# First layer of a fused network: the qkv product goes first in TensorE's step, bias additions move to other steps, the opening gets one more readerless product

## What was changed

GpSimd sets the matrix of ones before the identity, and TensorE's opening multiplies ones by ones as soon as they are set: eight such products instead of seven, and one more behind the transposes of the first quarter of x. Nothing reads their results. In TensorE's loop the product of block s+1 becomes the first work of step s in all steps; before, it stood behind the numerator, the transpose of the output, the context and the transpose of q, except in step 0. The four bias additions move from GpSimd's steps 2, 3, 4 and 5 to its steps 0, 4, 8 and 10.

```diff
--- before.py
+++ after.py
@@ -406,6 +406,7 @@
 
 
         BURST = (2, 4, 5, 7)
+        BIAS_AT = (0, 4, 8, 10)
 
         def normalised(layer, c):
             return 2 * (NC * layer + c + 1)
@@ -548,10 +549,10 @@
                 pool.wait_ge(s_pool, n[0])
 
 
+            g.memset(ones[:], 1.0).then_inc(s_const, 1)
             link(g.memset(ident[:], 0.0))
             g.affine_select(out=ident[:], in_=ident[:], compare_op=ALU.not_equal, fill=1.0, base=0,
                             pattern=[[-1, P]], channel_multiplier=1).then_inc(s_const, 1)
-            g.memset(ones[:], 1.0).then_inc(s_const, 1)
             g.memset(qkv[:, :, 384:400], 1.0).then_inc(s_ones, 1)
             link(g.memset(mask144[:], 1.0))
             m1 = mask144[:, 0:P].rearrange("p (h e) -> p h e", e=HDIM0)
@@ -638,10 +639,10 @@
                     t = slice(2 * b, 2 * b + 2)
                     pool.wait_ge(s_onum, b + 1)
                     g.tensor_tensor(o0[:, t, :], o0[:, t, :], qkv[:, t, 0:P], ALU.add).then_inc(s_o0, 1)
-                if 2 <= s < 2 + NC:
-                    if s == 2:
+                if s in BIAS_AT:
+                    if s == BIAS_AT[0]:
                         pool.wait_ge(s_bp, 16)
-                    add_bias(0, s - 2, 0)
+                    add_bias(0, BIAS_AT.index(s), 0)
                 if s in (8, 11, 12, 14):
                     ln_rstd(0, (s - 8) // 2)
 
@@ -1662,11 +1663,13 @@
                 for _ in range(times):
                     te.matmul(ps[:, bank, :], ident[:], wT[:, 0:BANK], start=True, stop=True)
 
+            pe.wait_ge(s_const, 1)
+            for _ in range(8):
+                te.matmul(ps[:, 7, 0:P], ones[:], ones[:], start=True, stop=True)
             pe.wait_ge(s_const, 2)
-            for _ in range(7):
-                te.matmul(ps[:, 7, 0:P], ident[:], ones[:], start=True, stop=True)
             weights_in(0)
             x_transpose(0, 0)
+            te.matmul(ps[:, 7, 0:P], ones[:], ones[:], start=True, stop=True)
 
             pe.wait_ge(s_ones, 1)
             def qkv_product(b):
@@ -1683,8 +1686,8 @@
             qkv_product(0)
             keep_clock(2)
             for s in range(BATCH + 6):
-                if s == 0:
-                    qkv_product(1)
+                if s + 1 < BATCH:
+                    qkv_product(s + 1)
                 if s + 1 < NC:
                     x_transpose(0, s + 1)
                 if 3 <= s < BATCH + 3:
@@ -1722,8 +1725,6 @@
                     for i in range(2):
                         mm = te.transpose(ps[:, 7, P * i:P * (i + 1)], qkv[:, 2 * b + i, 0:P], ident[:])
                     mm.then_inc(s_qtp, 1)
-                if 0 < s < BATCH - 1:
-                    qkv_product(s + 1)
                 if s >= BATCH:
                     for k in (2 * (s - BATCH) + 1, 2 * (s - BATCH) + 2):
                         if k < len(wgroups):
```

## The program it belongs to

```python
q, k, v = (x @ W.T + b for W, b in ((Wq, bq), (Wk, bk), (Wv, bv)))   # 16 heads of 8
q = softmax(q, axis=-1); k = softmax(k, axis=-1)                     # over the 8 of a head
D_inv = 1.0 / (q * k.sum(tokens)).sum(-1)
context = einsum('bhnd,bhnv->bhdv', k, v)
out = einsum('bhqd,bhdv->bhqv', q, context) * D_inv + q
x = layernorm(x + out @ Wp.T + bp)
# then ffn0, attention 1, MoE, SSM, ternary layer, SSD, channel mix: each with its layer norm
```

## The kernel as it stood

| what | measured |
|---|---|
| median of 3 runs | 489.07 us (488.45 to 489.94) |
| profiled execution | 491.02 us, with a span of 489.3 us |
| busy share of the span, TensorE, VectorE, ScalarE, GpSimd | 92%, 64%, 44%, 41% |
| busy from 24 to 32 us: TensorE, VectorE, ScalarE, GpSimd | 6.34, 6.66, 1.80, 7.32 of 8.00 us |
| the bias additions of this layer (L587) | start at 21.39, 24.95, 29.66, 33.64 us, 1.27 or 1.28 us each |
| x transposes of the first quarter (L1644) | 5.78 to 6.84 us |
| xT copied out of PSUM (L790), first time | 6.87 to 7.47 us |
| first work of the next layer on TensorE (L1760) | 54.08 us |

### Its profile

The page is one execution under the profiler, slowest core; times in us unless marked ns, Lnnn a source line. Parts: engine busy times, 40 slices in busy tenths (PEclk is TensorE's granted clock), DMA queues, the critical chain, the costliest instruction groups (busy, mean ns, idle before and its releaser), DMA issues.

```text
span 489.3 us, 7368 instructions
## 1 busy us (share of the span) xinstructions
PE 448.5 (92%) x2539; PEld 323.6 (66%) x2539; DVE 313.2 (64%) x844; ACT 216.2 (44%) x428; POOL 199.3 (41%) x236
## 2 busy tenths in 40 slices
PE   7778899899999999999999999889889989999892
PEld 5447578667787676666666679568456646767672
DVE  1788815289989863333333216889696979977685
ACT  2324642696535356333333223001773963563435
POOL 3696498101108592000000003476760326875524
PEclk9999999999999999999999999989899999999998
DMA  6940000400000000222222000000000000000002
GB/s 127 287 90 1 2 1 1 125 2 1 1 1 1 1 0 1 63 63 62 62 63 62 2 0 1 1 0 3 0 1 0 1 1 0 2 0 2 1 0 86
DMA packets 24812, 13.70 MB, mean 28 GB/s; under 512 B 7100, under 2 KB 24392, under 8 KB 24776
## 3 DMA queue, kind: packets, MB, share of 16 engines
q1 hardware_dynamic: 24776, 13.24, 10.3%
HBM read 12.18 MB, written 1.05 MB: 27 GB/s over the span
## 4 chain that ended last, share of the span: by engine, by line
PE 66%; DVE 15%; POOL 6%; ACT 6%; issue 5%; POOLq 0%; ACTq 0%; DVEq 0%
PE ps L1966 7%; PE ps L1928 5%; PE ps L1970 5%; PE ps L1901 4%; PE ps L1806 3%; DVE arena_b L1487 3%; PE ps L1767 3%; PE ps L1760 3%; PE ps L2015 3%; PE ps L1824 3%; PE ps L1814 3%; PE ps L1644 2%; PE ps L2166 2%; PE ps L1679 2%; DVE bn L1187 2%
## 5 line engine op out<-in xcount | busy, mean ns | idle before, releaser
L604 POOL TENSOR_SCALAR rstd<-mv 128x4 f32<-128x4 f32 x32 | 7.9, 246 | 199.9 <-issue 106.4
L1388 DVE TENSOR_TENSOR arena_a<-ps,arena_b 128x320 f32<-128x320 f32 (+1 forms) x64 | 31.4, 491 | 67.9 <-PE ps L1970 53.5
L960 ACT ACTIVATE arena_b<-ps 128x320 f32<-128x320 f32 (+1 forms) x64 | 27.9, 436 | 58.9 <-PE ps L1966 58.9
L1966 PE MATMUL ps<-arena_b,arena_a 128*128 128x320 f32 x128 | 46.4, 444 | 2.0 <-DVE arena_a L1388 1.0
L1195 DVE TENSOR_SCALAR x_tok<-x_tok,mv,rstd 128x128 f32<-128x128 f32 x76 | 29.2, 446 | 13.2 <-POOL rstd L607 12.5
L607 POOL TENSOR_TENSOR rstd<-rstd,mhalf 128x4 f32<-128x4 f32 x32 | 34.8, 1089 | 2.7
L1966 PEld LDWEIGHTS ps<-arena_b,arena_a 128*128 128x128 f32 x128 | 22.8, 189 | 16.7 <-issue 8.1
L1185 DVE TENSOR_TENSOR x_tok<-ps,x_tok 128x512 f32<-128x512 f32 x20 | 13.7, 683 | 31.4 <-PE ps L1767 15.1
L1970 PE MATMUL ps<-arena_b,arena_a 128*128 128x320 f32 x96 | 33.7, 432 | 0.0
L1290 DVE SCALAR_TENSOR_TENSOR arena_a<-arena_a 128x128 f32<-128x128 f32 x126 | 33.4, 347 | 0.0
L1187 DVE BATCH_NORM_STATS2 bn<-x_tok 128x6 f32<-128x128 f32 x128 | 27.9, 281 | 1.1
(11 more groups left out here) (289 smaller groups left out, 1083.7 us busy)
## 6 DMA issues: line engine op xcount, KB each, us to landing
arena_a<-in_L_ffn_w SPq DMA_DIRECT2D x16, 192.0 KB, 2.8
arena_a<-in_L_ffn_w SPq DMA_DIRECT2D x8, 224.0 KB, 2.4
x_tok<-in_L_attn_x SPq DMA_DIRECT2D x4, 256.0 KB, 6.7
arena_a<-in_L_ffn_w SPq DMA_DIRECT2D x32, 32.0 KB, 2.5
out<-x_tok SPq DMA_DIRECT2D x4, 256.0 KB, 2.3
arena_a<-in_L_ffn_w SPq DMA_DIRECT2D x2, 256.0 KB, 6.6
arena_a<-in_L_attn_W_q SPq DMA_DIRECT2D x1, 512.0 KB, 5.2
arena_a<-in_L_attn_W_k SPq DMA_DIRECT2D x1, 512.0 KB, 6.6
```

What stands on the lines that cost most here:

```text
L960: a.activation(esil[dst, n % 2, :], ps[src, 4 + n % 2, 0:HALF_SLOTS], ACT.Silu).then_inc(s_sil, 1)
L1388: v.tensor_tensor(eh[r, e % 2, j, HALF_SLOTS * hb:HALF_SLOTS * (hb + 1)], ps[r, (6 if full else 4) + m % 2, 0:HALF_SLOTS], esil[r, m % 2, ...
L1966: te.matmul(ps[:, 4 + n % 2, 0:HALF_SLOTS], ew13[e % 2][:, at:at + P], rhs, start=True, stop=True).then_inc(s_eh1, 1)
```

## A guess before measuring

The chain of waits behind the first 54 us was taken as mostly TensorE, with its clock the main gain in the opening. Minus 1.9 us (opening) and plus 1.9 us (loop) cancel: 489.0 us, range 487.1 to 491.0.

## Timing with the edit

The edit cost 0.77% of the run time.

The changed kernel takes 493.05 us (median of 5 runs, 492.07 to 494.94) against 489.07 us of the kernel before (5 runs, 487.75 to 490.77): ratio 1.0077, 95% interval 1.0053 to 1.0101. It is slower. The forecast of 489.0 us and its range up to 491.0 us missed. The profiled execution took 492.26 us, with a span of 490.5 us. In what follows an evacuation is VectorE's copy of a product out of PSUM, with the bias added.

A forecast was written before the change was run, and what follows sets the result against it.

The forecast's parts named there:

- The biases in steps 8 and 10 fit gaps of GpSimd: Late loop steps: the bias additions moved to steps 8 and 10 fit GpSimd's gaps; no loss was counted for them.
- the tail only passes the loop's shift on: Behind the last evacuation: the tail passes on the loop's plus 1.9 us.
- The new opening saves 1.9 us: Opening: readerless products start about 0.7 us earlier, first product likelier than not at full rate, minus 1.9 us in all.
- the old gap of 0.73 us: Opening: TensorE's idle time just before the first product, most of which the earlier readerless products were to fill.
- 1.44 and 0.4 us: Opening: minus 1.44 us for the first product at full rate, about 0.4 us less for two readerless products behind it.
- 490.8: Whole kernel: the time in us forecast if TensorE's clock does not rise earlier.
- The product in front makes a step a single chain of 4.6 us: Loop: evacuation 0.96, product 1.46, numerator to context 1.68, mask and division about 0.5; plus 1.9 us at the last evacuation.
- GpSimd, full with the bias, held the old loop: Old loop: evacuations 3.98 us apart with GpSimd full because of the 1.28 us bias; moving the biases gives little.
- A shift of the first 54 us goes to the end about whole: Behind the first 54 us: waits are mostly TensorE's, so a shift of that stretch reaches the end about whole.

## Looking back

### Why the prediction was wrong

The main cause of the loss is the bias addition that the change put into GpSimd's step 10. It runs over VectorE's normalisation of the first quarter of x and stretches it from 1.95 to 2.92 us; TensorE waits 2.17 us instead of 1.19 for what follows, its granted clock falls (0.86 from 48 to 60 us, 1.00 before: between the levels of 2.4 and 1.2 GHz, part of the stretch lies at the lower one), and the transposes and the projection of the layer take 4.23 us instead of 2.96. With the additions in steps 0, 3, 4 and 8, so that none is left in step 10, the kernel took 490.58 us instead of 493.05, and its ratio to the kernel before was 1.0023 (0.9995 to 1.0051) instead of 1.0077 (1.0053 to 1.0101). With all four back in their old steps it took 490.54 us. Three variants that kept the addition in step 10 (TensorE's wait filled, the product's order put back, the opening put back) took 492.20, 492.75 and 493.46 us.

Point by point, with a second profile of the kernel before (489.79 us, near its median of 489.84 us over 31 runs) as the measure. There the next layer starts on TensorE at 52.30 us, in the changed kernel at 56.21: 3.91 us later.

- **"The biases in steps 8 and 10 fit gaps of GpSimd", and the tail only passes the loop's shift on: wrong for step 10, and the step that cost most.** The addition does fit in time, but a gap of GpSimd is not free for VectorE. The tail from the last evacuation (VectorE's copy of the last product out of PSUM) to the next layer grew from 17.86 us (34.44 to 52.30) to 20.09 us (36.12 to 56.21), by 2.23 us: 0.97 us for the normalisation, 1.27 us for the passes at the fallen clock (0.01 is rounding). The two were parted in the trace by filling TensorE's wait with readerless products: the normalisation stayed at 2.93 us and the projection's sixteen passes went back from 2.90 to 2.05 us. The kernel then took 492.20 us, with a ratio of 1.0050 (1.0027 to 1.0074) that overlaps the changed kernel's, so what the clock's part is worth in the whole time is not settled.
- **The new opening saves 1.9 us because the first product then runs at full rate: wrong in size, since the measure was one execution.** The first profile of the kernel before had 2.90 us for this product and its second evacuation at 13.96 us, against 12.27 us in the changed kernel, so against that profile 1.69 us were gained. The second profile of the same kernel had 1.53 us for the product and its first evacuation at 9.20 us, against 9.36 us in the changed kernel. With the old opening put back into the changed kernel the first evacuation came at 9.30 us and the time was 493.46 us. So in two of three profiled executions the old opening was as fast as the new one; the five with the new opening all had 1.53 us. The earlier start was lost besides: TensorE then stood for 0.62 us until the weights had landed, and for 0.56 us before the first product, so most of the old gap of 0.73 us stayed. How often the late rise occurs is open. "TensorE: Matmul & The Clock Gate" of the Trainium skill, in the section "What's actually happening", says that the moment at which the clock rises differs from run to run for the same kernel; the two profiles agree. The forecast's own sum is a little off here too: 1.44 and 0.4 us make 1.84, and without the gain of 1.9 it would come to 491.0 us, not 490.8.
- **The product in front makes a step a single chain of 4.6 us, and costs 1.9 us by the last evacuation: right in mechanism, and near in size.** The step took 4.42 us. From the first evacuation to the last it was 26.76 us (9.36 to 36.12) against 25.24 (9.20 to 34.44) in the second profile of before: 1.52 us more. With the order put back this stretch was 25.02 us. The time was 492.75 us all the same: in the profiled execution the slow stretch of the clock then covered nearly all of the projection's sixteen passes (3.67 us instead of 2.90), so the time alone doesn't show this cost.
- **GpSimd, full with the bias, held the old loop: wrong, though without effect on the sum.** With the old order and no bias in the step, the evacuations stayed 3.98 us apart.
- **A shift of the first 54 us goes to the end about whole: holds only to within about 1.8 us for one execution.** From the start of the next layer to the end of the span, the eight profiled executions took 434.0 to 435.8 us, though no edit touches that part. TensorE's granted clock fell in that part too, to between 0.91 and 0.99 over some stretches of 20 us between 140 and 360 us, and not in the same ones in every execution; whether that makes the whole difference is not shown. So of the 3.91 us between the two executions above 2.4 are left in their spans (488.1 and 490.5 us), and with TensorE's wait filled the next layer started 1.59 us earlier, but the span was 490.4 us.

So one gain of 1.9 us was counted from a single execution and was not there against another, one loss of 2.23 us was not seen, and the loop's loss of 1.5 us was. That the evacuations of the changed kernel and of the first profile end level, as forecast, is luck for the same reason. That the medians of the two kernels without the addition in step 10 (490.58, and 490.54 with all biases back) stay about 0.7 us above 489.84 would fit the loop, but both intervals include a ratio of 1, and this stays open.

### What to carry to other kernels

Before work is moved into an idle stretch of GpSimd, look at what VectorE does in that stretch: an instruction of 334 ns there became one of 1312 ns, and whoever waits for it pays. Look next at the wait of TensorE behind it, since a wait made somewhat longer can cost more in clock than in waiting (1.27 us against 0.97 here, by the start of the next layer). A gain that rests on when TensorE's clock rises should be read from more than one profile of the unchanged kernel: the same opening reached its first evacuation at 10.61 us in one and at 9.20 us in the other. The same holds for a gain read at one point in the middle: 1.59 us there became 0.1 us of span here when the wait was filled.

### What the runs showed of the hardware that was not expected

VectorE's normalisation (32-bit floats, one tensor, per-partition scalars) doesn't slow in part beside a GpSimd addition, it lasts as long as the addition does: 760 ns at most beside additions of about 0.7 us, 1312 ns beside one of 1.28 us, 334 ns alone. The additions had started about 0.05 us before it. "SBUF — State Buffer" of the Trainium skill, in the section "SBUF: two separate sides", describes a pair of ports that GpSimd shares with some of VectorE's instructions: whichever starts first has it for its whole instruction, and the other is blocked. The durations here agree.

TensorE's clock fell after a wait of 2.17 us between stretches of short transposes, and not in the kernels where the same wait was 1.19 or 1.20 us. Behind the same wait of 2.17 us the granted clock from 48 to 60 us was 0.86 in the changed kernel and also with the product's order or the opening put back. What it cost depended on the work that lay in the slow stretch: the transposes before them were slow too in the changed kernel (1.06 us for those of x) and its sixteen passes took 2.90 us (2.69 on the chain); with the product's order put back the transposes took 0.60 us as before, and the sixteen passes 3.67 us.
